# First cross attention: the normalised token tile is split into its two bf16 parts before it is turned, and one DMA transpose turns both

### Which function is being tuned?

```python
x = x + _L0_attn_ref(_layernorm(x), W_q, W_k, W_v)     # ends as Q * global_feat
x = x + _L0_xattn_ref(_layernorm(x), ctx, ctx, mask, Wq, Wk, Wv, Wo)

def _L0_xattn_ref(query, key, value, mask, Wq, Wk, Wv, Wo):   # 16 heads of 32, 77 context rows
    Q, K, V = proj(query, Wq), proj(key, Wk), proj(value, Wv)
    attn = softmax(mask_and_causal(Q @ K.T / sqrt(32)))
    return (attn @ V) @ Wo
```

### What was edited?

For tiles 2 to 15, counted from 0, ScalarE casts `xn` itself (tokens on partitions, in SBUF) to the high part, VectorE subtracts that from `xn` to get the low part, and both parts stand side by side in one buffer `split` of 128 x 1024 bf16. SyncE issues one DMA transpose of that buffer, which writes the eight turned 128 x 128 blocks into `xT`, where TensorE reads them for the queries. Tiles 0 and 1 keep the way over TensorE and PSUM. `xn` and `split` have one buffer each, `xT` has two. The diff:

```diff
@@ -476,9 +476,10 @@
         ph = Phase(nc, ctx, "x0")
         WQ, WO = range(2)
         moved = ph.sb("moved", [P, 2, D])
-        xn = ph.sb("xn", [P, 2, D])
-        xh = ph.sb("xh", [P, 2, DC, P], BF16)
-        xl = ph.sb("xl", [P, 2, DC, P], BF16)
+        xn = ph.sb("xn", [P, D])
+        split = ph.sb("split", [P, 2, D], BF16)
+        xT = ph.sb("xT", [P, 2, 2 * DC, P], BF16)
+        xh, xl = xT[:, :, 0:DC], xT[:, :, DC:2 * DC]
         qT = ph.sb("qT", [P, 2, DC, P])
         stats = ph.sb("stats", [P, 2, 6])
         mv = ph.sb("mv", [P, 2, 2])
@@ -519,7 +520,14 @@
                  "integers_ready").split()
         (unit_ready, new_stats_done, new_mv_ready, root_ready, new_xn_ready, peak_ready, bounded, factor_ready, rounded,
          integers_ready) = (ph.sem(n) for n in names)
+        x_turned = [ph.sem(f"x_turned{p}") for p in range(2)]
         block = ctx.enter_context(nc.Block())
+        BY_PE = 2
+
+        def turned(eng, t):
+
+            if t >= BY_PE:
+                eng.wait_ge(x_turned[t % 2], (t - BY_PE) // 2 * 16 + 16)
 
         def early(stage):
 
@@ -539,6 +547,13 @@
         def chunk(stage):
 
             return lambda t, p: stage(t) if t < FFN_CHUNKS else None
+
+        @block.sync
+        def _(sp):
+            for t in range(BY_PE, TB):
+                reached(sp, xl_ready, t)
+                freed(sp, qT_psum, t)
+                sp.dma_start_transpose(xT[:, t % 2], split[:].rearrange("p h n -> p (h n)")).then_inc(x_turned[t % 2], 16)
 
         @block.gpsimd
         def _(pool):
@@ -601,16 +616,21 @@
             def normalise(t, p):
 
                 reached(dve, rstd_ready, t)
-                freed(dve, xnT_psum, t)
-                nc.vector.tensor_scalar(xn[:, p, :], x[:, t], mv[:, p, 0:1], rstd[:, p:p + 1],
+                if 1 <= t <= BY_PE:
+                    dve.wait_ge(xnT_psum, t)
+                freed(dve, xl_ready, t, back=1)
+                nc.vector.tensor_scalar(xn[:], x[:, t], mv[:, p, 0:1], rstd[:, p:p + 1],
                                         ALU.subtract, ALU.mult).then_inc(xn_ready, 1)
 
             def low_xn(t, p):
 
                 reached(dve, xh_ready, t)
-                freed(dve, qT_psum, t)
-                nc.vector.tensor_tensor(xl[:, p].rearrange(flat), psT, xh[:, p].rearrange(flat),
-                                        ALU.subtract).then_inc(xl_ready, 1)
+                if t < BY_PE:
+                    nc.vector.tensor_tensor(xl[:, p].rearrange(flat), psT, xh[:, p].rearrange(flat),
+                                            ALU.subtract).then_inc(xl_ready, 1)
+                else:
+                    turned(dve, t - 1)
+                    nc.vector.tensor_tensor(split[:, 1], xn[:], split[:, 0], ALU.subtract).then_inc(xl_ready, 1)
 
             def tops(chunks):
 
@@ -743,9 +763,13 @@
 
             def high_xn(t, p):
 
-                reached(act, xnT_psum, t)
-                freed(act, qT_psum, t)
-                nc.scalar.copy(xh[:, p].rearrange(flat), psT).then_inc(xh_ready, 1)
+                if t < BY_PE:
+                    reached(act, xnT_psum, t)
+                    nc.scalar.copy(xh[:, p].rearrange(flat), psT).then_inc(xh_ready, 1)
+                else:
+                    reached(act, xn_ready, t)
+                    turned(act, t - 1)
+                    nc.scalar.copy(split[:, 0], xn[:]).then_inc(xh_ready, 1)
 
             def keep_pT(chunks):
 
@@ -778,10 +802,12 @@
         def _(pe):
             def turn_xn(t, p):
 
+                if t >= BY_PE:
+                    return
                 reached(pe, xn_ready, t)
                 freed(pe, xl_ready, t, back=1)
                 for c in range(DC):
-                    mm = nc.tensor.transpose(psT[:, c * P:(c + 1) * P], xn[:, p, c * P:(c + 1) * P], ident[:])
+                    mm = nc.tensor.transpose(psT[:, c * P:(c + 1) * P], xn[:, c * P:(c + 1) * P], ident[:])
                 mm.then_inc(xnT_psum, 1)
 
             def out_projection(t, p):
@@ -798,6 +824,7 @@
             def queries(t, p):
 
                 reached(pe, xl_ready, t)
+                turned(pe, t)
                 freed(pe, qT_ready, t, back=1)
                 for j in range(DC):
                     for n, (w, s) in enumerate([(x0.wh, xh), (x0.wh, xl), (x0.wl, xh)]):
```

### What does the profiler show before the change?

How to read it: one execution, slowest core, us unless ns; L and a number is a source line. 1 busy time by engine, 2 the same in 40 slices (tenths; PEclk the granted TensorE clock), 3 DMA queues, 4 the chain that set the end, 5 groups by cost and what they waited for, 6 DMA issues and landing times. The chain is left out here.

```text
span 1072.2 us, 25307 instructions; the slowest of 8 cores (1061.7 to 1072.2 us)
## 1 busy us (share of the span) xinstructions
PE 967.8 (90%) x9835; PEld 653.0 (61%) x9835; DVE 748.6 (70%) x1571; ACT 649.2 (61%) x1427; POOL 362.2 (34%) x634
## 2 busy tenths in 40 slices
PE   5999985999999859989869999999999987998996
PEld 2454444766766424444447778777778756587885
DVE  5435425799789546799836888888888885566553
ACT  4234372677777548888947656666656544327663
POOL 2433433333233126788730122232222134332000
PEclk9999996899999878999989999999999997999999
DMA  8500900000000060000020000010000002405550
GB/s 260 179 2 2 313 1 1 2 2 1 2 2 3 1 207 1 1 2 1 1 86 2 2 2 2 2 41 3 2 2 2 2 2 65 175 26 171 184 171 27
DMA packets 14607, 52.25 MB, mean 49 GB/s; under 512 B 2763, under 2 KB 3019, under 8 KB 11672
## 3 DMA queue, kind: packets, MB, share of 16 engines
q1 hardware_dynamic: 14488, 50.63, 14.6%
HBM read 49.58 MB, written 1.05 MB: 47 GB/s over the span
## 5 line engine op out<-in xcount | busy, mean ns | idle before, releaser
L739 ACT ACTIVATE x_probs<-x_banks,x_ntop 128x77 f32<-128x77 f32 x256 | 79.6, 337 | 32.1 <-DVE x_ntop L621 32.1
L1224 PE MATMUL f_banks<-store_store,f_qhT 128*128 128x512 bf16 x256 | 57.9, 379 | 2.3 <-DVE all_x L1126 1.5
L2406 DVE TENSOR_TENSOR store_store<-store_store 128x1024 bf16<-128x1024 f32 x30 | 37.2, 1241 | 27.8 <-ACT store_store L2484 27.7
L739 ACT ACTIVATION_READ_ACCUMULATOR x_probs<-x_banks,x_ntop 128x1 f32 x256 | 55.7, 218 | 0.0
L412 PE MATMUL a_banks<-a_wh,a_xh 128*128 128x512 bf16 x192 | 51.0, 388 | 3.6 <-DVE a_wl L273 1.6
L1214 PE MATMUL f_banks<-store_first,f_qxT 128*128 128x512 bf16 x128 | 41.6, 409 | 13.5 <-ACT f_qxT L1141 13.5
L1988 PE MATMUL a_banks<-a_xh,store_wh 128*128 128x128 bf16 x512 | 50.6, 222 | 3.2 <-ACT a_v L1813 1.8
L1090 DVE SCALAR_TENSOR_TENSOR f_hid<-f_banks,store_scale,f_b 128x512 f32<-128x512 f32 x64 | 45.2, 745 | 10.6 <-DMA f_b<-in_b_f 7.3
L2736 PE MATMUL l_banks<-all_x,store_store 128*128 128x256 bf16 x384 | 48.4, 277 | 4.2 <-DVE all_x L2462 3.2
L412 PE MATMUL a_banks<-a_wh,a_xl 128*128 128x512 bf16 x192 | 51.1, 390 | 0.0
L1988 PE MATMUL a_banks<-a_xl,store_wh 128*128 128x128 bf16 x512 | 50.4, 222 | 0.0
(11 more groups left out here) (421 smaller groups left out, 2853.1 us busy)
## 6 DMA issues: line engine op xcount, KB each, us to landing
store_store<-in_w_f SPq DMA_DIRECT2D x32, 512.0 KB, 3.6
store_store<-in_w_f SPq DMA_DIRECT2D x8, 1024.0 KB, 17.2
all_x<-in_x SPq DMA_DIRECT2D x16, 256.0 KB, 2.9
store_store<-in_w_x SPq DMA_DIRECT2D x4, 1024.0 KB, 9.2
store_store<-in_w_a SPq DMA_DIRECT2D x4, 512.0 KB, 10.5
f_b<-in_b_f SPq DMA_DIRECT2D x5, 256.0 KB, 6.5
store_store<-in_w_a SPq DMA_DIRECT2D x4, 256.0 KB, 5.7
store_store<-in_w_x0q SPq DMA_DIRECT2D x1, 1024.0 KB, 10.7
```

Source lines behind the costliest of these rows:

```text
L739: e = nc.scalar.activation(probs[:, p, h], psS(j)[:, n], ACT.Exp, bias=ntop[:, p, h:h + 1], accum_out=total[:, p, h:h + 1])
L1224: mm = nc.tensor.matmul(psY, qhT[:, p, c, :], ffn.down(c), start=c == 0, stop=c == FC - 1)
L2406: nc.vector.tensor_tensor(wl[:, r].rearrange("p w c t -> p (w c t)"), raw[:, r], wh[:, r].rearrange("p w c t -> p (w c t)"), ALU.subtract) ...
```

### What were the times without the change?

| what | before |
|---|---|
| profiled execution | 1073.94 us, span of the core shown 1072.2 us |
| cross attention, its `xn` written | first at 168.0 us, last at 339.4 us, 16 times |
| busy in 233 to 256 us (23 us) | PE 21.87, DVE 21.16, ACT 17.09, POOL 7.26 us |
| busy in 325 to 348 us (23 us) | PE 22.88, DVE 20.71, ACT 18.25, POOL 9.70 us |
| granted TensorE clock in both stretches | 1.00 |
| DMA share in both stretches | 0.01 |
| VectorE's addition of `moved` (L592), 16 times | shortest 681, median 686, longest 2009 ns |

### What was predicted before the run?

VectorE's list, with its short waits for the exponentials, was taken to set the pace. With nearly nothing gained on TensorE and 9 us lost to the subtraction, 1073.9 + 9 = 1083 us, range 1071 to 1104 us.

### Faster or slower?

The edit hardly moved the run time (+0.40%).

The kernel takes 1077.65 us after the change (median of 7 runs) beside 1073.43 us for the kernel before in the same jobs (7 runs). The ratio after to before is 1.0040, with a 95% interval of 1.0029 to 1.0052: 4.3 us slower. Two of the seven runs after and one of before had the cores of a die at a lower granted clock throughout, and are left out of the ratio.

The account below looks back on a forecast made before the run.

Parts of the forecast that it names:

- VectorE sets the pace, and a shorter TensorE list only waits longer: Iterations of about 12 us: TensorE already waits 0.39 us for VectorE's probabilities, so a list 0.61 us shorter mostly waits longer.
- the subtraction would lose 0.65 to 0.7 us for each colliding tile: VectorE's subtraction, overlapping GpSimd's `moved`, would end at about 252.0 instead of 251.3, moving everything behind it on VectorE.
- this is paid 14 times (14 x 0.67 = 9 us): The subtraction's delay on VectorE was counted for 14 tiles at 0.67 us each, adding 9 us.
- almost nothing of the 8.5 us taken from TensorE would be gained: Four transposes leave TensorE, 14 x 0.61 = 8.5 us; nearly none of it was expected to be gained.
- the DMA transpose, taken at up to twice the 2.9 us of a plain load, would fit: Between subtraction and next queries: 5.8 us, about one more before TensorE's slack is used; each microsecond beyond costs up to 14.

### Why was the prediction right in direction and wrong in size?

**Main cause.** The kernel became 4.3 us slower (ratio 1.0040) because VectorE's subtraction now reads two SBUF tensors while GpSimd makes its product of two SBUF tensors, and takes 1.38 us instead of 0.68, ending 0.55 us after the product. With the normalised tile put into PSUM, and all the rest of the change kept, the subtraction took 0.68 us beside the same product and the kernel 1070.01 us (0.9976 of before, interval 0.9965 to 0.9986). With that one operand read from SBUF in the old kernel and nothing else changed (the values of the low part then come in the wrong layout, the work is the same), it took 1077.43 us (1.0044, interval 1.0031 to 1.0056). Two SBUF operands cost nothing by themselves: beside no product, as for the last tile, the subtraction took 0.68 us. The Trainium skill, "SBUF — State Buffer", section "Who interferes with whom", states: "A DVE instruction with two SBUF inputs contends with a GpSimd instruction that reads SBUF". By that rule the subtraction collides in SBUF and not in PSUM, and both runs agree, with 1.38 and 0.68 us.

In what follows iteration 1 runs from the start of the first normalised tile of this stage to that of the second, and so on to iteration 15; the times are means over the eight cores.

**That VectorE sets the pace, and a shorter TensorE list only waits longer: right for most iterations.** TensorE's wait for the probabilities grew from 0.39 to 1.47 us with the change (the idle time of its weight loads; that of its matmuls, used below, is then 1.29 us). Without the collision and with TensorE's list shorter by 0.61 us the iterations 5 to 9 took 12.04 us, against 12.05 before.

**That the subtraction would lose 0.65 to 0.7 us for each colliding tile: right.** It lost 0.70, and the iterations 5 to 9 grew from 12.05 to 12.74 us.

**That this is paid 14 times (14 x 0.67 = 9 us): this step failed.** Nine iterations pay, 5 to 9 and 12 to 15: against the kernel whose subtraction reads from PSUM they are longer by 9 x 0.70 = 6.3 us. Against the kernel before it is 5.9 us, since iteration 12 took 12.13 us there, held back by TensorE, and takes 12.44 with the collision, with the four transposes or without. Of the other five subtractions, three overlap the product in part or not at all: on core 5 they take 1.02 and 0.69 us at the start of the stage and 0.68 at its end. The two others collide, 1.37 and 1.38 us, at 275.19 and 287.51 us on that core, in the iterations 10 and 11, but lie where TensorE sets the pace; VectorE has slack there. With the collision alone put into the old kernel these two took 10.46 and 11.20 us, as before (10.47 and 11.21). That could have been read before the change, as these rows of VectorE's timeline in the kernel before (core 5) show, the first two from iteration 10, the others from 11:

```profile
...
277.97 0.69 DVE L647 TENSOR_TENSOR all_x<-x_banks,all_x 128x512 f32<-128x512 f32 x1 [0.87 <-PE x_banks L795]
...
280.84 0.86 DVE L621 TENSOR_REDUCE x_ntop<-x_banks 128x4 f32<-128x308 f32 x2 [0.51 <-PE x_banks L829]
...
286.49 0.86 DVE L621 TENSOR_REDUCE x_ntop<-x_banks 128x4 f32<-128x308 f32 x2 [0.28 <-PE x_banks L829]
...
289.17 0.69 DVE L647 TENSOR_TENSOR all_x<-x_banks,all_x 128x512 f32<-128x512 f32 x1 [0.94 <-PE x_banks L795]
...
292.04 0.86 DVE L621 TENSOR_REDUCE x_ntop<-x_banks 128x4 f32<-128x308 f32 x2 [0.51 <-PE x_banks L829]
...
```

Between the last chunk of the weights and the first of the early tiles VectorE has less to do and waits for TensorE behind its subtraction: 0.87 and 0.51 us in the first of these iterations, 0.28, 0.94 and 0.51 us in the second. A delay of 0.70 us falls into such waits. I had carried one iteration of about 12 us over the whole stage.

**That almost nothing of the 8.5 us taken from TensorE would be gained: too low, the smaller miss.** Without the collision the change brings 2.6 us (0.9976). The iterations show where: 2 to 4 shrink by 2.2 us together (10.59 + 11.42 + 13.55 against 10.34 + 10.68 + 12.34), 11 by 0.44 and 12 by 0.39. In the first ones TensorE is busy without a gap, and on part of the cores still at its lower clock for a time, as the stretch of 197 to 210 us on core 5 before shows (granted clock 0.88, PE 13.00 of 13.00 us):

```profile
...
197.00:210.00 13.00, 13.00 (x141) 9.70 (x139) 10.13 (x18) 7.21 (x30) 3.18 (x3) 0.88 0.01 2
...
```

Not all of those 2.2 us is the saving: the same iteration varies by up to 1.6 us from core to core in one run. In iteration 4 the cores without that delay can be compared: 12.75 to 12.78 us on four cores before, 12.32 to 12.37 on all eight with the change and no collision, so some 0.43 us is the saving there. For 2 and 3 the two can't be told apart cleanly.

**The books of the stage,** from the mean iterations after less before: 5 to 9 +3.5, 12 to 15 +2.4, 10 +1.0, 11 -0.4, 2 to 4 -1.5: together +4.9 us, of which the mean span of the cores shows 3.9 and the ratio 4.3.

**That iteration 10 would lose 1 us to the granted clock: not foreseen.** On five of eight cores the clock fell to the lower level there behind TensorE's longer wait (1.29 us), and the iteration took about 12.1 us instead of 10.47. With four transposes put back on TensorE, whose result nobody reads (wait 0.29 us), all eight cores kept 10.46 us, and so they did without the four transposes and without the collision (wait 0.85 us). One profiled run each; that the longer idle time does it is the likeliest reading, and not shown.

**That the DMA transpose, taken at up to twice the 2.9 us of a plain load, would fit: right.** It landed in 3.1 us, with 2.0 us to spare in the iteration read. The Trainium skill, "DMA: Bandwidth & Descriptors", section "Latency and other measured facts", gives 261 GB/s for DMA transposes with a non-contiguous middle dimension, measured on one kernel, and about 350 to 400 GB/s for contiguous ones; an estimate from the lower figure is 262,144 bytes / 261 GB/s = 1.0 us for this tile. The measured 3.1 us run from issue to landing, and no run here shows how much of them is the moving of the bytes; the measurement decides.

### What carries over to other kernels?

When work moves from PSUM to SBUF, look at what GpSimd is doing at that moment: the operand's place decided 0.7 us a colliding tile here, more than the 0.61 us of the four transposes that were saved. Multiply a cost per iteration only by the iterations in which that engine sets the pace, and read those from its waits, one kind of iteration at a time. A free PSUM bank as the place of an intermediate kept the gain of this change and dropped its cost (1070.01 us, 0.9976 of the kernel before).

### What did the runs show that was not expected?

- Where TensorE had less work and waited longer, its clock fell: with the change (1.29 us of waiting in a steady iteration) the granted clock of 205 to 285 us was 0.96 on core 5 and fell for a time on all eight cores, and iteration 10 was 11.48 instead of 10.46 us in the mean. With the same work gone but no collision (0.85 us), and with the four unused transposes put back (0.29 us), it stayed at 1.00. That the wait is the cause is not shown.
- VectorE's tile written to PSUM took 0.82 us instead of 0.55 in SBUF, and cost the iteration nothing, since its wait for the exponentials shrank from 0.56 to 0.31 us.
- A DMA transpose of 256 KB from SBUF to SBUF landed in 3.1 us (median), near the 3.3 us of a plain load of 256 KB in the same execution.
